# One barrier per phase, key-value sums by a matrix of ones, contiguous runs in HBM, and expert 0's second layer in three loads

### Which function is being tuned?

```python
x = x + self_attention(layernorm(x))                    # 16 heads, rotary, causal
x = x + cross_attention(layernorm(x), ctx)              # 16 heads, causal
# experts: 32 of them, each picks 8 tokens per sample
probs = softmax(logits, over tokens); vals, idx = top_k(probs, 8)
merged = einsum('bked,bke->bed', x[idx], vals)
h = gelu(merged @ w1 + b1)                              # per expert: 512 -> 2048
o = h @ w2 + b2                                         # 2048 -> 512
x = x + scatter(o * vals)
# norm attention
q, k, v = x @ Wq.T + bq, x @ Wk.T + bk, x @ Wv.T + bv   # of layernorm(x)
q, k = q / norm(q), k / norm(k)
x = x + q * sum(k * v, over tokens)
x = x + cross_attention(layernorm(x), ctx)              # keys, values of ctx: made in the expert phase
x = x + linear_fp8(x)
```

### Which lines change?

- The clearing of a phase's semaphores moves into the start of the next block, and the barrier behind it goes; one clear and one barrier stay at the end.
- The second layer of the experts, the context, the keys and the values are laid out so that each partition's data is one run in HBM (32 KB for the second layer, where it was four of 8 KB; 4 KB for the others, where it was four of 1 KB).
- Expert 0's second layer is loaded in three parts of 2, 1 and 1 MB: beside the raw key and value weights, which now take only half of that buffer, then as each of those is split.
- The wait for the stores of the selection moves from the end of routing into the expert phase.
- In the norm phase, k times v is scaled by the inverse norms on ScalarE and VectorE and added over the two token tiles; the sum is split in a high and a low half, and TensorE adds over partitions with two products with ones. The transposes of the next sample move from ahead of the last unit into its middle.

```diff
 class Phase:
-    def clear(self):
-        self.nc.clear_and_free_semaphores(self.sems)
-        self.nc.all_engine_barrier()
+    def leave(self):
+        self.used += self.sems
+
+    def block(self):
+        if self.used:
+            self.nc.clear_and_free_semaphores(self.used)
+            self.used.clear()
+        return self.ctx.enter_context(self.nc.Block())
...
 def expert_phase
         def load_w2(sp, e, s):
-            sp.dma_start(w2_s[s][:, :, :, :], w2[e, 0:HID].rearrange("(n p q) m -> p n q m", n=Q, q=NQ)).then_inc(w2_in[s], 16)
+            sp.dma_start(w2_s[s][:, :, :, :], w2[e, 0:HID].rearrange("(p n q) m -> p n q m", n=Q, q=NQ)).then_inc(w2_in[s], 16)

         def context(i):
-            return ctxT[i].rearrange("(k p) s -> p k s", p=P)
+            return ctxT[i]
...
-            kv_stage = w2_s[0].rearrange("p n q m -> p (n q) m")
+            kv_stage = w2_s[0][:, Q - 2:Q, :, :].rearrange("p n q m -> p (n q) m")
+            first_w2 = w2[0, 0:HID].rearrange("(p n q) m -> p n q m", n=Q, q=NQ)
...
             @block.sync
             def _(sp):
                 for i, w in enumerate((wk, wv)):
                     sp.dma_start(kv_stage[:, i * KD:(i + 1) * KD, :], w.rearrange("(k p) m -> p k m", p=P)).then_inc(kv_in[i], 16)
                 load_w1(sp, 0, 0)
+                sp.dma_start(w2_s[0][:, 0:Q - 2, :, :], first_w2[:, 0:Q - 2]).then_inc(w2_first, 16)
...
-                sp.wait_ge(kv_lo, 2 * KD)
-                load_w2(sp, 0, 0)
+                sp.wait_ge(kv_lo, KD)
+                sp.dma_start(w2_s[0][:, Q - 2:Q - 1, :, :], first_w2[:, Q - 2:Q - 1]).then_inc(w2_first, 16)
                 sp.wait_ge(m_full, NG // 2)
                 load_w1(sp, 1, 1)
+                sp.wait_ge(kv_lo, 2 * KD)
+                sp.dma_start(w2_s[0][:, Q - 1:Q, :, :], first_w2[:, Q - 1:Q]).then_inc(w2_in[0], 16)
                 sp.wait_ge(m_full, NG)
                 load_w2(sp, 1, 1)
...
-                    act.dma_start(sel_d[g * G:(g + 1) * G].rearrange("b e s -> (b e) s"), pr[:, g, :]).then_inc(stored, 16)
+                    act.dma_start(sel_d[g * G:(g + 1) * G].rearrange("b e s -> (b e) s"), pr[:, g, :]).then_inc(sel_stored, 16)
...
-                act.wait_ge(stored, 16 * NG)
...
-                            act.dma_start(keys_d[bass.ds(i, 1)].rearrange("o g p s -> p (o g) s"), k_sb[:, :, :]).then_inc(k_stored, 16)
+                            act.dma_start(keys_d[bass.ds(i, 1)].rearrange("o p g s -> (o p) g s"), k_sb[:, :, :]).then_inc(k_stored, 16)
...
-                            act.dma_start(values_d[:, bass.ds(i, 1)].rearrange("g o p t c -> p (g o) t c"), v_sb[:, :, :, :]).then_inc(v_stored, 16)
+                            act.dma_start(values_d[bass.ds(i, 1), 0:P].rearrange("o p g t c -> (o p) g t c"), v_sb[:, :, :, :]).then_inc(v_stored, 16)
...
+                act.wait_ge(sel_stored, 16 * NG)
...
+                    dve.wait_ge(sel_stored, 16 * NG)
...
 def norm_attention_phase
             def body(n, i, s, last):
-                for t in range(T):
-                    if t == 1 and not last:
-                        rstds(n + 1)
+                def product(t):
                     pool.wait_ge(c_ok, 3 + NU * n + 2 * t + 2)
                     pool.tensor_tensor(prod[:, t, :], t_sb["k"][:, t, :], t_sb["v"][:, t, :], ALU.mult).then_inc(prod_ok, 1)
-                for j in range(2):
+
+                def inverse_norms(j):
                     pool.wait_ge(sq_ok, 1 + 4 * n + 2 * j + 2)
                     pool.tensor_tensor(rn[:, 2 * j:2 * j + 2], ssq[:, 2 * j:2 * j + 2], minus_half[:, :], ALU.pow).then_inc(rn_ok, 1)
+
+                product(0)
+                inverse_norms(0)
+                if not last:
+                    rstds(n + 1)
+                product(1)
+                inverse_norms(1)
...
-                    if u == 5 and not last:
-                        transposes(n + 1)
                     pe.wait_ge(c_ok, NU * n + u + 1)
-                    split_products(pe, C[u % 3][:, :], [
-                        ((xT[0][:, s, k, t * P:(t + 1) * P], xT[1][:, s, k, t * P:(t + 1) * P]),
-                         (w[which][0][:, k, :], w[which][1][:, k, :])) for k in range(KD)]).then_inc(p_full, 1)
-                pe.wait_ge(prod_ok, 2 * n + 2)
-                pe.wait_ge(rn_ok, 2 * n + 1)
-                for t in range(T):
-                    mm = pe.matmul(KV[:, :], rn[:, t:t + 1].to_broadcast([P, P]), prod[:, t, :], start=(t == 0), stop=(t == T - 1))
-                mm.then_inc(kv_full, 1)
+                    for part in ((0, 1) if u == 5 else (None,)):
+                        if part == 1 and not last:
+                            transposes(n + 1)
+                        mm = split_products(pe, C[u % 3][:, :], [
+                            ((xT[0][:, s, k, t * P:(t + 1) * P], xT[1][:, s, k, t * P:(t + 1) * P]),
+                             (w[which][0][:, k, :], w[which][1][:, k, :])) for k in range(KD)], part)
+                    mm.then_inc(p_full, 1)
+                pe.wait_ge(total_lo, n + 1)
+                pe.matmul(KV[:, :], ones_r[:, :], total[0][:, :], start=True, stop=False)
+                pe.matmul(KV[:, :], ones_r[:, :], total[1][:, :], start=False, stop=True).then_inc(kv_full, 1)
...
+                    if j == 1:
+                        act.wait_ge(prod_ok, 2 * n + 1)
+                        act.wait_ge(rn_ok, 2 * n + 1)
+                        act.activation(prod[:, 0, :], prod[:, 0, :], ACT.Copy, scale=rn[:, 0:1]).then_inc(scaled_ok, 1)
+                    if j == 2:
+                        act.wait_ge(total_ok, n + 1)
+                        act.activation(total[0][:, :], prod[:, 1, :], ACT.Copy).then_inc(total_hi, 1)
                     if j == 2 and not last:
                         take_hi(n + 1, 1 - s)
...
+                    if u == 4:
+                        dve.wait_ge(prod_ok, 2 * n + 2)
+                        dve.wait_ge(scaled_ok, n + 1)
+                        dve.scalar_tensor_tensor(prod[:, 1, :], prod[:, 1, :], rn[:, 1:2], prod[:, 0, :], ALU.mult, ALU.add).then_inc(total_ok, 1)
+                        dve.wait_ge(total_hi, n + 1)
+                        dve.tensor_tensor(total[1][:, :], prod[:, 1, :], total[0][:, :], ALU.subtract).then_inc(total_lo, 1)
                     if u == 4 and not last:
                         take_lo(n + 1, 1 - s)
...
-    made["ctx_1024"] = np.asarray(inputs["ctx_1024"]).transpose(0, 2, 1)
+    made["ctx_1024"] = np.asarray(inputs["ctx_1024"]).reshape(n_batch, S, KD, P).transpose(0, 3, 2, 1)
+    rows = w2[:, 0:-1].reshape(w2.shape[0], -1, P, 512 // P, D).transpose(0, 2, 1, 3, 4).reshape(w2.shape[0], -1, D)
...
-    keys_d = scratch("keys", (n_batch, KD, P, S))
-    values_d = scratch("values", (KD, n_batch, P, T, P))
+    keys_d = scratch("keys", (n_batch, P, KD, S))
+    values_d = scratch("values", (n_batch, P + 1, KD, T, P))
...
     norm1(x2, x4)
     last(x4, out)
+    nc.clear_and_free_semaphores(used)
+    nc.all_engine_barrier()
```

More of the change, by code:

```diff
@@ L37, with __init__ @@
 class Phase:
-    def __init__(self, nc, name):
-        self.nc, self.name, self.ctx, self.sems = nc, name, ExitStack(), []
+    def __init__(self, nc, name, used):
+        self.nc, self.name, self.ctx, self.sems, self.used = nc, name, ExitStack(), [], used
     def __enter__(self):
         self.ctx.__enter__()
-        self.ctx.callback(self.clear)
+        self.ctx.callback(self.leave)
         return self
@@ L255, in normalise, with attention_phase @@
         ins.then_inc(self.normed, 1)
-def attention_phase(nc, name, n_batch, x_in, x_out, consts, wq, wk, wv, wo, d_head, causal, order,
+def attention_phase(nc, name, used, n_batch, x_in, x_out, consts, wq, wk, wv, wo, d_head, causal, order,
                     over, gate=None, ctxT=None, bq=None, bk=None, bv=None, bo=None, rope=None):
@@ L308, in attention_phase @@
     C_USER, C_LAST = (None, None) if rotary else (user(("Q", "V")), user(("Q", "V"), True))
-    with Phase(nc, name) as ph:
+    with Phase(nc, name, used) as ph:
         A = [ph.bank(f"A{i}") for i in range(2)]
@@ L401, in staged @@
                 eng.wait_ge(w_lo[LAST_IN[stage]], 1)
-        block = ph.ctx.enter_context(nc.Block())
+        block = ph.block()
         @block.sync
@@ L446, in body @@
                         sp.wait_ge(c_lo, 2 * r + 2)
-                        sp.dma_start(c_t[:, :, :], ctxT[r + 1].rearrange("(k p) s -> p k s", p=P)).then_inc(c_ok, 16)
+                        sp.dma_start(c_t[:, :, :], ctxT[r + 1]).then_inc(c_ok, 16)
                 o = ("O", 1)
@@ L1046, in over_ring, with expert_phase @@
         body(n - r + s, n // r - 1, s, s == r - 1)
-def expert_phase(nc, n_batch, over, consts, gate_w, w1, w2, sel_d, out_d, ctxT, wk, bk, wv, keys_d, values_d):
+def expert_phase(nc, used, n_batch, over, consts, gate_w, w1, w2, sel_d, out_d, ctxT, wk, bk, wv, keys_d, values_d):
     E = gate_w.shape[1]
@@ L1058, in expert_phase @@
     NQ = HID // (P * Q)
```

(73 more changed lines are left out.)

### What did one profiled run look like?

The page is one execution under the profiler, slowest core; times in us unless marked ns, Lnnn a source line. Parts: engine busy times, 40 slices in busy tenths (PEclk is TensorE's granted clock), DMA queues, the critical chain, the costliest instruction groups (busy, mean ns, idle before and its releaser), DMA issues. The chain is left out here.

```text
span 3402.3 us, 72145 instructions
## 1 busy us (share of the span) xinstructions
PE 3081.5 (91%) x23816; PEld 2301.2 (68%) x23832; DVE 2084.2 (61%) x5258; ACT 1396.6 (41%) x4594; POOL 1316.7 (39%) x1982
## 2 busy tenths in 40 slices
PE   7999999999997999999969877877779996999997
PEld 6788888888885777887744333333357774777775
DVE  7676676666664888888852111122156666888885
ACT  5344444444443555555541111110021114777774
POOL 3454554454452344444410000000022223888886
PEclk9999999999998999999989899898889998999998
DMA  3000000000102111121359999999731113222221
GB/s 121 32 18 31 24 18 25 31 18 18 37 13 77 61 50 49 55 68 49 118 230 424 427 426 425 426 425 426 322 114 57 57 49 113 76 82 76 88 83 35
DMA packets 145368, 448.74 MB, mean 132 GB/s; under 512 B 11604, under 2 KB 62808, under 8 KB 124824
## 3 DMA queue, kind: packets, MB, share of 16 engines
q1 hardware_dynamic: 126808, 429.56, 32.6%
q10 hardware_dynamic: 18496, 18.35, 1.5%
HBM read 395.45 MB, written 52.43 MB: 132 GB/s over the span
## 5 line engine op out<-in xcount | busy, mean ns | idle before, releaser
L505 POOL TENSOR_TENSOR cross_prob<-cross_prob,cross_rsum 128x128 f32<-128x128 f32 (+1 forms) x512 | 255.2, 528 | 347.9 <-DVE cross_rsum L952 347.6
L505 POOL TENSOR_TENSOR self_prob<-self_prob,self_rsum 128x128 f32<-128x128 f32 (+1 forms) x512 | 287.1, 586 | 243.4 <-DVE self_rsum L952 243.3
L1944 POOL TENSOR_TENSOR last_prob<-last_prob,last_rsum 128x256 f32<-128x256 f32 x512 | 298.6, 614 | 92.5 <-DVE last_rsum L2280 90.2
L758 ACT ACTIVATE self_prob<-self_S,self_neg_max 128x128 f32<-128x128 f32 (+1 forms) x512 | 211.6, 424 | 207.5 <-DVE self_neg_max L944 207.4
L1600 POOL MEMSET norm_minus_half<- 128x2 f32 x1 | 0.1, 100 | 738.7 <-POOLq L53 738.7
L499 POOL TENSOR_TENSOR self_QK_T<-self_QK_T,self_turned 128x512 f32<-128x512 f32 x128 | 166.3, 1300 | 280.5 <-DVE self_QK_T L868 278.8
L2159 ACT ACTIVATE last_prob<-last_S,last_neg_max 128x256 f32<-128x256 f32 x512 | 237.8, 490 | 20.6 <-DVE last_neg_max L2276 20.6
L758 ACT ACTIVATE cross_prob<-cross_S,cross_neg_max 128x128 f32<-128x128 f32 (+1 forms) x512 | 209.7, 427 | 76.3 <-DVE cross_neg_max L944 75.3
L1489 DVE COPY experts_hidT<-experts_T 128x512 f32<-128x512 f32 x32 | 22.1, 691 | 283.5 <-PE experts_T L1380 283.5
L2276 DVE TENSOR_REDUCE last_neg_max<-last_S 128x2 f32<-128x512 f32 x256 | 165.9, 681 | 32.3 <-PE last_S L2070 32.1
L2090 PE MATMUL last_T<-last_ident,last_prob 128*128 128x128 f32 x1024 | 161.8, 281 | 19.1 <-DVE last_probT L2285 15.3
(11 more groups left out here) (324 smaller groups left out, 9702.4 us busy)
## 6 DMA issues: line engine op xcount, KB each, us to landing
moe_w<-in_L_ffn_w SPq DMA_DIRECT2D x32, 4096.0 KB, 34.7
late_x<-in_L_ffn_w SPq DMA_DIRECT2D x32, 4096.0 KB, 39.6
front_spare<-in_ctx SPq DMA_DIRECT2D x32, 512.0 KB, 11.2
front_x_t<-in_x SPq DMA_DIRECT2D x16, 512.0 KB, 3.6
self_res<-in_x SPq DMA_DIRECT2D x16, 512.0 KB, 3.6
x<-self_res SPq DMA_DIRECT2D x16, 512.0 KB, 2.8
front_x_t<-x SPq DMA_DIRECT2D x16, 512.0 KB, 4.8
cross_res<-x SPq DMA_DIRECT2D x16, 512.0 KB, 3.7
```

The costliest lines, as they stand in the source:

```text
L505: ins = pool.tensor_tensor(pr, pr, rsum[:, h, t:t + 1].to_broadcast([P, KQ[t]]), ALU.mult)
L758: ins = act.activation(prob[:, h % NP, SOFF[t]:SOFF[t] + KQ[t]], SC[h % G][:, SOFF[t]:SOFF[t] + KQ[t]], ACT.Exp, bias=neg_max[:, h, t:t + ...
L1944: ins = pool.tensor_tensor(pr, pr, rsum[:, h, t:t + 1].to_broadcast([P, S]), ALU.mult)
```

### How fast was the old version?

| what | value |
|---|---|
| time, median of 3 runs | 3399.25 us (3394.81 to 3401.97) |
| the profiled execution | 3404.09 us, span 3402.3 us |
| TensorE busy over the span | 3081.5 us (91%) |
| DMA rate and share, 1758 to 1762 us (routing) | 0 GB/s, 0.00 |
| DMA rate and share, 1900 to 2400 us (experts) | 426 GB/s, 1.01 |
| TensorE busy there | 397.16 of 500 us |
| norm phase, 2492 to 2830 us | TensorE 326.20 of 338 us, DVE 223.77, ACT 60.92, POOL 87.37; DMA share 0.15 |
| last store of the norm phase issued, first load of the next phase | 2829.94 us, 2834.74 us (that store lands after 3.6 us) |

### What happened to the run time?

The edit saved 1.2% of the run time.

The changed kernel took 3357.52 us (median of 4 runs, 3355.44 to 3361.74) against 3399.72 us; the ratio is 0.9879, 95% interval 0.9864 to 0.9895, about 42 us less. The profiled execution took 3358.55 us, with a span of 3356.8 us.

The account below looks back on a forecast made before the run. TensorE or the DMA engines were taken to bound the places touched, and their gains to add up: 3399 - 6 - 10 - 14 - 3 = 3366 us. The range was 3345 to 3386 us, 8 times in 10.

Parts of the forecast that it names:

- Early start and early load: Experts: moving the store wait starts them about 6 us earlier, loading expert 0's second layer early protects that; 6 us for both.
- The store's wait: End of routing: the last selection store, queued behind weights, holds the barrier; experts begin at 1782.26 us, about 6 us later than needed.
- Longer runs: Expert phase: stores and contexts fall to the loads' lower DMA price per MB, some 11 us; 10 counted.
- The norm phase: Norm rounds: shorter sum and unwaited transposes offer 1.7 us, later low half of next input cuts it to 0.9; 14 us.
- Barriers: Changes of phase: each costs about 1.2 us without the landing; half of it saved, five times, is 3 us.
- The rival: Norm phase: new DVE and ACT chain 2.5 us late each round, longer runs bring nothing; about 3407 us, chance of slower 0.02.

Follow-up runs that it names:

- one load: The kernel after, with expert 0's second layer loaded at once when both raw weights are split, over the whole buffer; 3369.9 us, 12.4 us more than after.
- all runs back: The kernel after, with the layouts of before for the second layer, context, keys and values (8 KB and 1 KB runs); 3368.16 us, 10.6 us more than after.

### Why was the prediction right, and where it was not?

The forecast was 3366 us, within 3345 to 3386, and faster; 3357.5 us were measured. It was a sum of four terms, 33 us: the early start of the experts together with the early load 6 us, longer runs 10, the norm phase 14, barriers 3. Measured were 42 us, and the first term alone is too small by about 8 (12.4 and some 2 where 6 were forecast). The outcome has three causes. The largest is the norm phase, where TensorE sets the end: 16.2 us shorter in the profiles. The other two are in routing and experts (21.6 us shorter in the profiles), where the DMA engines set the end. They are fed earlier: with expert 0's second layer loaded at once again, the kernel took 12.4 us more. And they move longer runs: with all layouts back it took 10.6 us more.

- **Early start and early load, 6 us: mis-sized, and for a wrong reason.** The step said that the start of the experts, held back by the landing of the selection's stores, was the gain, and that the early load only kept the stream from eating it. It is the other way round. In the kernel with one load the experts began 8 us earlier than in before and, once the longer runs are taken off, about 2 us of gain are left for that. This is a remainder; no kernel changed the start alone. The stage ends when its bytes have moved, so what counts is DMA time that was idle and is now used: the share from 1720 to 1800 us is 0.92, with one load 0.77, which is 12 us. Only 7.3 us of them are the 3.1 MB of expert 0. Most of the rest I had not seen in the diff: expert 1's first layer stood behind a wait that was not its own, and is now issued 3.5 us sooner.
- **The store's wait.** The 7.4 us that VectorE idled before the experts were read rightly as a landing behind weights, but either part of the change alone removes most of them. With the wait moved and one load, 0.67 us of idle time are left; with the wait put back and the early loads kept, 1.68 us, and that kernel took 0.4 us more than after.
- **Longer runs, 10 us: right in size (10.6), by luck, as its parts were wrong.** The step gave it to the stores and contexts, with "a little" for the second layer. With the second layer's runs of 8 KB back and the 4 KB runs of the others kept, the kernel took 7.1 us more, and 1.96 of the 2.42 MB gained in 400 us were gone; the 3.5 us left for the others are not clear of the noise. The price of the stores did fall (7.1 to 6.3% of the engines for 10 MB, 0.71 to 0.62% a MB), though not to that of the loads, and they are 10 of 172 MB; the loads fell only from 0.589 to 0.581% a MB, on 162 MB. I had priced the stores from a row and the second layer from none. The Trainium skill (DMA: Bandwidth & Descriptors, Specifications) gives 512 B as the least transfer for line rate. All these runs are longer, and still 1.2% more bytes move in 400 us (170.55 to 172.51 MB) when the second layer's go from 8 to 32 KB; here the measurement decides.
- **The norm phase, 14 us: right in size (16.2), with one wait unforeseen.** The step was that the shorter sum and the unwaited transposes offer 1.7 us a sample, and that the low half of the next input, which VectorE makes later, takes back nearly half. Per sample the phase went from about 21.0 to 20.0 us. The sum by ones alone brought 14.4 us, the transposes alone 6.8, both 16.2, so they do get in each other's way. But TensorE waits only 3.6 us in all for the low half of the input, 0.2 us a sample and not 0.7 or 0.8. The larger wait is for the low half of the sum itself, 5.7 us, which the step did not have. Nor does the step say how 2.05 us of new work ahead of the input's low half delay it by only 1.1 us.
- **Barriers, 3 us: consistent, not isolated.** The step was half of 1.2 us at each of five changes of phase. From the issue of the norm phase's last store to the next phase's first load 4.80 us became 4.21, and from the last store before routing to routing's first load 3.01 became 2.13. The other kernels agree within 0.02 us, those with the old barriers and those with the new. At five changes this makes 3 to 4.4 us, an estimate from these two; no kernel changed the barriers alone. It is the size of the 4 us of the 42 that lie outside routing, experts and norm, but the stretch before routing scatters by 4 us between kernels with the same code there, so their cause stays open.

The rival, a chain on VectorE and ScalarE that comes 2.5 us too late each sample, did not arise: that chain costs TensorE 0.6 us a sample (9.3 us over 16). The 3407 us given for it do not follow from the stated terms either: 2.5 us lost against 1.7 gained, 16 times, with 6 and 3 us of gain and no longer runs, make about 3403.

### What carries over to other kernels?

In a stage that ends when its bytes have moved, count the DMA time that stands idle ahead of it, and look at every load whose issue stands behind another's wait in the same queue; an earlier start of the compute engines was worth little by itself here, some 2 us for 8. A price per byte that falls by 1.4% on the queue that takes 94% of the engines is worth more than one that falls by 12% on the queue that takes 7%. Two savings on the same engine can be sized alone, but where both move work onto the same helper engines their sum has to be read from the next wait.

### What did the hardware show that I had not expected?

Issuing can itself take long. The queue of issues of before, four loads of a first layer in the saturated stretch:

```profile
1859.76 8.91 SPq L1076 DMA_DIRECT2D moe_w<-in_L_ffn_w  x1
...
1876.73 3.62 SPq L1076 DMA_DIRECT2D late_x<-in_L_ffn_w  x1
...
1900.11 12.48 SPq L1076 DMA_DIRECT2D moe_w<-in_L_ffn_w  x1
...
1920.72 3.03 SPq L1076 DMA_DIRECT2D late_x<-in_L_ffn_w  x1
```

In after such an issue takes 0.33 us, and with only the second layer's runs back 0.33 to 0.34; with all runs back it is up to 11.0 us again. So it goes with the 1 KB runs of contexts, keys and values. The DMA engines stayed full all the same (share 1.02 from 1850 to 1950 us in before), so it cost nothing that shows here.

Longer runs of one queue go with a later landing on the other. A store of the values landed after a median of 22.2 us in before (1 KB runs beside loads of 8 and 32 KB), 16.6 us in after (4 KB beside 32 KB), and 8.1 us with the second layer's runs of 8 KB back. The rows of the three kernels, in this order:

```profile
values<-experts_v_sb ACTq DMA_DIRECT2D x16, 512.0 KB, 22.2
...
values<-experts_v_sb ACTq DMA_DIRECT2D x16, 512.0 KB, 16.6
...
values<-experts_v_sb ACTq DMA_DIRECT2D x16, 512.0 KB, 8.1
```
